# Taking apart z2 earlier, and projecting it between the last z1 steps, in a graph layer with residual and norm

## The diff under test

Taking z2 apart starts at turn 20 of ScalarE's and VectorE's loops (`TILES - LEAD`) instead of turn 22. z2's chunk 0 is projected after z1 step 21 and its chunk 1 after z1 step 23, chunk 2 after the gate rows, and chunk 3 between z1's chunks 1 and 2. Before, each chunk of z2 was projected just ahead of the same chunk of z1. The work is the same.

```diff
-    TAKE_Z2 = TILES - KT
+    TAKE_Z2 = TILES - LEAD
+    EARLY_P2 = {TILES - LEAD + 1: 0, TILES - LEAD + 3: 1}
...
+            def project_z2(c):
+                project(z2[c], z2_hi, z2_lo, 1, c, slice(0, D), p2_done)
...
                 sum_z1(j)
                 if j + LEAD < TILES:
                     sum_z2(j + LEAD)
+                if j in EARLY_P2:
+                    pe.wait_ge(lo_ready, len(PIECES))
+                    pe.wait_ge(z2_lo_ready, KT)
+                    project_z2(EARLY_P2[j])
             sum_rows()
-            pe.wait_ge(lo_ready, len(PIECES))
+            project_z2(len(EARLY_P2))
+            turn_rows()
+            pe.wait_ge(z1_lo_ready, KT)
             for c in range(CHUNKS):
-                if c == CHUNKS - 1:
+                if c == len(EARLY_P2):
 
                     pe.wait_ge(gate_adds, 1)
                     pe.wait_ge(denoms_ready, 1)
-                project(z2[c], z2_hi, z2_lo, 1, c, slice(0, D), p2_done)
-                if c == 0:
-                    turn_rows()
-                    pe.wait_ge(z1_lo_ready, KT)
+                    project_z2(CHUNKS - 1)
                 for n, cols in enumerate(pieces_of(c)):
```

## What the kernel has to compute

```
gate_a = sigmoid(concat(A @ x, x) @ Wa.T + ba)
gate_b = sigmoid(concat(A @ x, x) @ Wb.T + bb)
h      = x @ W_sa
score  = (h @ a_left)[:, None] + (h @ a_right)[None, :]
e      = where(A != 0, exp(-leaky_relu(score, 0.01)), 0)
x_a    = (e / (sum(e, axis=1) + 1e-5)) @ h
x_b    = A @ (x @ W_gcnb) + b_gcnb
out    = layernorm(x + sigmoid(gate_a * x_a + gate_b * x_b))
```

## The kernel as it stood

| | |
|---|---|
| time, median of 3 (range) | 149.36 us (149.11 to 149.96) |
| span of the profiled execution, its slowest core | 147.3 us |
| spans of the 8 cores | 145.7 to 147.3 us |
| busy: TensorE, VectorE, ScalarE, GpSimd | 93%, 80%, 53%, 26% |
| TensorE from 100.0 to 108.0 us, and from 108.0 to 112.0 us | busy 8.00 and 3.71 us |
| VectorE from 100.0 to 108.0 us, and from 108.0 to 112.0 us | busy 7.41 and 3.90 us |
| one z1 step after z2 is complete | 12 matmuls, 0.19 us apart: 2.25 us |
| one projection | 12 matmuls, 0.23 us apart: 2.8 us |
| last z1 step ends, about | 115.3 us |
| TensorE's last matmul ends, about | 140.6 us |
| second mix of the last chunk starts (VectorE) | 140.67 us |
| in the chunk work: q L743, stats L761, mix L749, add L756 | 0.75, 0.68, 0.75, 0.69 us |

### Its profile

How to read it: one execution, slowest core, us unless ns; L and a number is a source line. 1 busy time by engine, 2 the same in 40 slices (tenths; PEclk the granted TensorE clock), 3 DMA queues, 4 the chain that set the end, 5 groups by cost and what they waited for, 6 DMA issues and landing times. The chain is left out here.

```text
span 147.3 us, 2160 instructions; the slowest of 8 cores (145.7 to 147.3 us)
## 1 busy us (share of the span) xinstructions
PE 136.6 (93%) x680; PEld 123.1 (84%) x680; DVE 118.1 (80%) x232; ACT 78.3 (53%) x167; POOL 37.7 (26%) x78
## 2 busy tenths in 40 slices
PE   7888999999999999999999999999999999999910
PEld 7656799999899999898998989999989677777810
DVE  3365999986999999999999999999989515645773
ACT  3534486553474756665656568687865508031240
POOL 7940000007633240607070620010000000044160
PEclk9999999999999999999999999999999999999995
DMA  4999999580486346253647514220000000002204
GB/s 52 274 271 310 304 309 334 135 205 6 97 279 163 100 90 169 41 185 114 188 138 187 145 71 142 76 73 0 0 0 0 0 4 0 0 0 58 60 0 116
DMA packets 10820, 17.28 MB, mean 117 GB/s; under 512 B 1713, under 2 KB 5249, under 8 KB 10809
## 3 DMA queue, kind: packets, MB, share of 16 engines
q1 hardware_dynamic: 7065, 11.61, 27.3%
q0 software_dynamic: 3744, 5.54, 15.5%
HBM read 16.29 MB, written 0.85 MB: 116 GB/s over the span
## 5 line engine op out<-in xcount | busy, mean ns | idle before, releaser
L520 PE MATMUL bank<-e_hi,x_hi 128*128 128x416 f32 x104 | 37.3, 359 | 1.1 <-DVE e_lo L634 0.6
L504 PE MATMUL bank<-adj,x_hi 128*128 128x416 f32 x104 | 36.7, 353 | 0.8 <-DVE x_lo L608 0.8
L504 PE MATMUL bank<-adj,x_lo 128*128 128x416 f32 x104 | 36.5, 351 | 0.0
L521 PE MATMUL bank<-e_lo,x_hi 128*128 128x416 f32 x104 | 36.4, 350 | 0.0
L522 PE MATMUL bank<-e_hi,x_lo 128*128 128x416 f32 x104 | 36.4, 350 | 0.0
L378 ACT ACTIVATE e_hi<-u,c_col 128x416 fp32r<-128x416 f32 x26 | 16.7, 644 | 25.3 <-DVE u L629 25.3
L292 POOL TENSOR_TENSOR gate_product<-x_own,w_row 128x512 f32<-128x512 f32 x8 | 12.8, 1604 | 54.6 <-ACT summed_product L436 29.7
L520 PEld LDWEIGHTS bank<-e_hi,x_hi 128*128 128x128 f32 x104 | 19.5, 188 | 4.1 <-DVE e_lo L634 3.8
L602 DVE CUSTOM_DVE_ANT_0 product<-stage,v_r 128x512 bf16<-128x512 f32 x22 | 22.8, 1034 | 0.0
L504 PEld LDWEIGHTS bank<-adj,x_hi 128*128 128x128 f32 x104 | 19.5, 188 | 1.8 <-issue 1.6
L366 ACT ACTIVATE u<-l_row,r_col 128x416 f32<-128x416 f32 x26 | 16.7, 644 | 7.6 <-DVE r_col L602 7.5
(11 more groups left out here) (106 smaller groups left out, 174.7 us busy)
## 6 DMA issues: line engine op xcount, KB each, us to landing
stage<-x_dram SPq DMA_DIRECT2D x22, 256.0 KB, 3.4
adj<-adj_t_dram POOLq DMA_DIRECT2D x26, 208.0 KB, 4.7
q<-w_sa_t_dram SPq DMA_DIRECT2D x4, 256.0 KB, 4.3
x_own<-x_dram SPq DMA_DIRECT2D x4, 256.0 KB, 8.7
stage<-w_gcnb_dram SPq DMA_DIRECT2D x4, 256.0 KB, 3.0
stage<-w_sa_dram SPq DMA_DIRECT2D x4, 256.0 KB, 3.0
out_dram<-y SPq DMA_DIRECT2D x3, 208.0 KB
w_row<-w_gate_row_dram SPq DMA_DIRECT2D x2, 256.0 KB, 16.3
```

Source lines behind the costliest of these rows:

```text
L504: ins = nc.tensor.matmul(z2[k][:, 0:OWN], part[:, d], adj[:, j % ADJ_RING, :], start=(j == 0 and part is hi), stop=(j == LAST and part is lo))
L520: nc.tensor.matmul(z1[k][:, 0:OWN], hi[:, d], e_hi[:, s, :], start=(j == 0), stop=False)
L521: nc.tensor.matmul(z1[k][:, 0:OWN], hi[:, d], e_lo[:, s, :], start=False, stop=False)
```

## On the chip

Run time went up by 7.4%.

The changed kernel takes 160.5 us (median of 4 runs, 159.9 to 161.11) against 149.66 us for the kernel before beside it (149.11 to 150.68): a ratio of 1.0741, 95% interval 1.0682 to 1.08. It is 7.4% slower, and the forecast of 160.0 us lay 0.5 us from it.

A forecast was written before the change was run, and what follows sets the result against it. TensorE, hardly idle with VectorE only just ahead, was to be held by the new wait for all four z2 remainders: 149.4 + 7.2 + 2.2 + 1.4 = 160.2 us; predicted 160.0 us, range 157.0 to 162.2.

The forecast's parts named there:

- The main cause: Before the first early projection: TensorE comes at 105.5 us to a new wait for all four z2 remainders, standing 8.0 us.
- When VectorE would be done: VectorE, e_lo of tiles 21 to 24: turns of 3.42 us from 101.87, the last remainder ending near 113.5 us.
- What the wait costs: TensorE up to the end of z1: 128.1 us against 115.3, 5.6 of it projections moved forward; net +7.2 us.
- short waits that go: TensorE's short waits of the kernel before, 0.7 us, counted as gone within the net +7.2 us.
- The clock: After TensorE's idle stretch: granted clock at half, 512-column matmuls 0.43 us apart rather than 0.23, adding about 2.2 us.
- The end of the kernel: Chunk 2's late mix pushes the last chunk's second mix from 0.1 to 1.5 us behind TensorE: +1.4 us.
- The route to the other side: Remainders ready when TensorE asks, only short waits go: 148.7 us; chances given: faster by over 0.5% 0.03, within 0.5% 0.02.

## Review

### Why the prediction was right

**The main cause.** The first early projection overwrites a bank of z2, so TensorE must wait until all four banks have been taken apart, and VectorE, which takes them one per turn of 3.4 us between its other work, ends the last one 8 us after TensorE comes. TensorE stood for 7.9 us in one wait. With the four banks taken apart in one turn and all else as changed, the wait was gone and the kernel took 150.4 us for 160.5.

**When VectorE would be done.** The forecast counted turns of 3.42 us, read off one such turn of the kernel before, and had the last of z2's four remainders (what VectorE writes to z2_lo) end near 113.5 us. It ended at 113.49, after turns of 3.41 us. It held because VectorE was busy nearly throughout that stretch before (7.41 of 8.00 us from 100 to 108 us), and its order of work alone sets the pace. Had the forecast taken the remainder's bare 0.6 us it would have missed the 0.6 us of each of three turns in which VectorE waits for ScalarE's copy. The last turn has no such wait, and the forecast's 1.3 us for it, given without a row, was 1.30 us.

**What the wait costs.** The forecast had 8.0 us of standing still less 0.7 us of short waits that go, near 7.2 us net. From the last z1 matmul's turn at 105.6 us to the projection at 113.64 it was 8.0 us. With the pause filled so that the clock stayed full, TensorE's work up to its last matmul was 7.1 us longer than before (27.1 + 19.7 against 39.7 us), which is the net size without the clock.

**The clock.** After the pause the first early projection was forecast to run for 2.2 us longer, from the pace of TensorE at the start of the kernel and from its granted clock after its last matmul. The granted clock fell from 1.00 to 0.50, from 2.4 to 1.2 GHz, between 108 and 109 us, 2.8 us after the start of the last matmul, and rose again between 118 and 119 us; the projection took 5.0 us, not 2.8. With the pause filled by 33 matmuls whose product nobody reads, the granted clock stayed at 1.00 and the stretch up to the gate rows (from the last z2 step on) shortened from 29.3 to 27.1 us, the time from 160.5 to 159.0 us (the intervals of the two times overlap, so it is the trace that decides). So the half clock is a second loss, caused by the first. The step was right, but it rested on less than it seems, and its size is in part luck. The rows of the kernel's start have a pace of 0.43 us at a granted clock that reads 1.00, so they did not show that the half clock makes this pace. And the 2.8 us were one core's: on the others the clock fell from 2.4 to 5.6 us after the start of the last matmul and stayed at half for 6.8 or 10.2 us, and the stretch up to the gate rows was 28.9 to 30.0 us, 1.8 to 2.9 us above that with the pause filled; 2.2 is the median.

The Trainium skill, "TensorE: Matmul & The Clock Gate", section "What's actually happening", says that a gate lets 4 of 8 clock pulses through when the engine is idle and all of them when it is busy. The trace agrees, with 0.50 and 1.00. The Trainium skill, "TensorE: Matmul & The Clock Gate", section "Wait — 56ns, not 53.3ns?", gives 426.7 ns from one matmul of 512 columns to the next at the lower clock, and 215.7 ns at the upper. The trace has 0.43 us at the lower, which agrees, and 0.23 us at the upper; the measurement decides.

**The end of the kernel.** The forecast was 1.4 us more between TensorE's last matmul and the end, since chunk 2's mix comes only one projection before the last chunk is done, and its mix, tanh, sum and statistics stand in front of the last chunk's. It was 1.5 us (4.4 us before, 5.9 after), and by the trace for this reason. VectorE still waited 0.77 us for TensorE ahead of chunk 2's mix at 147.41, so it had no backlog, and then needed 3.74 us to the last chunk's mix at 151.15, where TensorE had ended at 150.22. Before, a projection of z2 stood between each two of z1, and VectorE waited about 1.6 us for TensorE in each chunk (0.62 ahead of q and 1.02 ahead of the mix). With z2's last chunk projected between z1's last two again, and z1's first three therefore one behind the other, 0.9 of the 1.5 us came back. The 0.6 us that stayed had another cause, a backlog: the projections came 2.8 us apart, VectorE needs 3.7 us for a chunk, and from the first chunk's mix on it never waited for TensorE.

**The sum.** The loss was 9.4 us before the last matmul and 1.5 us behind it, as against forecasts of 7.2 + 2.2 = 9.4 and 1.4 us. The route to the other side, remainders ready in time, was priced at 148.7 us. With the remainders ready in time the kernel took 150.4 us, and 149.8 us with z2's last chunk back between z1's last two as well (149.3 us for the kernel before): the price left out the cost at the end. Even without its wait the change gains nothing that can be measured.

### What to carry to other kernels

Before work is moved to an earlier point of one engine, work out when its operands will be there from the program order of the engine that makes them: an engine that is busy 9 tenths of the time, as VectorE was here, delivers at the pace of its turns, not when the data are complete. If it has to deliver n pieces before anything can start, look at handing them over in one turn: all four took 2.1 us so here, and 10.3 us from the start of the first to the end of the last with one in each turn. Moving work forward also gives up an even spacing: when the projections of z2 no longer stood between those of z1, the results came 2.8 us apart and the next engine needed 3.7 us for each.

### What the runs showed of the hardware

A pause of 8.0 us of TensorE cost 10.2 us by the medians: the granted clock fell to half 2.4 to 5.6 us after the start of the last matmul, by core, and stayed there for 3.7 to 6.1 us of the work behind the pause. On five cores the half clock lasted 10.2 us and on three 6.8 us, in one and the same execution. Filling the pause with matmuls nobody reads kept the clock at 1.00 on all cores, but a float32 matmul of 96 columns took 0.22 us at full clock, counted as two in the profile, and 44 of them outlasted the wait by 1.8 us, which nearly ate the gain. With 33 of them the filling gave back the 2.2 us of the clock in the trace, 1.5 us of them in the time, and of the 8 us of the wait nothing.
